# Graph attention with residual layer norm: counting marks without a mask, and the order of the last scalings

### What is the reference?

```python
h = x @ Wn.T + bn
e = edge_attr @ We.T + be
a = leaky_relu(sum((h[src] + e) * attn, -1), 0.01)
a = exp(a - segment_max(a, dst)[dst])
a = a / (segment_sum(a, dst)[dst] + 1e-16)
agg = relu(segment_sum(h[src] * a[:, None], dst))
y = x + agg
out = (y - mean(y)) / sqrt(var(y) + 1e-5)      # over the 256 values of a node
```

### What does the change do?

The one-hot array of high parts becomes block diagonal: a cleared array of 12 x 12 x 10, in which VectorE writes only the diagonal blocks. Twelve products of 120 x 16, accumulated in one place, take the place of one product of 120 x 192, and the mask, the reduction and their buffers are gone; VectorE places the edges straight from PSUM. OFFSET_AT, LAG and the last two steps of CALM and BRISK (the turning back of alpha) come one step later. From tile 336 the variances are made for 8 tiles at a time, up to 384. The fixed 24 steps between projection and scaling hold until step 352 (now 25); from there a tile is scaled as soon as its group's nmr is due, one a step by ScalarE and one by POOL, and from step 391 a third by VectorE.

```diff
--- before.py
+++ after.py
@@ -98,7 +98,7 @@
 HS, HT = SPAN // LOW, P // LOW
 MR_ROWS = MS * HS
 NM = (NT + MT - 1) // MT
-HOT_SLOT, COUNT_SLOT, MASKED_SLOT, EDGES_SLOT, SPREAD_SLOT, HAS_SLOT = 1, 3, 5, 6, 8, 10
+HOT_SLOT, COUNT_SLOT, EDGES_SLOT, SPREAD_SLOT, HAS_SLOT = 1, 3, 6, 8, 10
 
 WT_AT, CONT_AT, CONT_BACK_AT, TURN_AT, SRC_AT, PARTS_AT = 6, 10, 24, 8, 9, 11
 CHECK_AT, SCORES_AT, FLAG_AT, WEIGHTS_AT, ZERO_FIRST = 18, 21, 20, 2, 4
@@ -127,8 +127,8 @@
 
 
 
-CALM = (2, 3, 4, 5, 6, 7, 8, 9, 10, 11, 11, 12, 14, 15)
-BRISK = (1, 2, 2, 3, 3, 4, 5, 6, 6, 7, 7, 8, 10, 11)
+CALM = (2, 3, 4, 5, 6, 7, 8, 9, 10, 11, 11, 12, 15, 16)
+BRISK = (1, 2, 2, 3, 3, 4, 5, 6, 6, 7, 7, 8, 11, 12)
 PACE = [None] + [BRISK] * 5 + [CALM] * (NB - 6)
 DONE = [-1] + [first_use(START[k]) - LEAD_M - PACE[k][-1] for k in range(1, NB)]
 (TURN, Z, LEAKY, RUNMAX, SEGMAX, SHIFT, EXPO, RUNSUM, SEGSUM, DENOM, RECIP, ALPHA, BACK, COLUMNS) = (
@@ -162,29 +162,43 @@
 
 
 
-VGROUPS = [(t, VAR) for t in range(0, NT - VAR - 6, VAR)]
-VGROUPS += [(VGROUPS[-1][0] + VAR, 4), (VGROUPS[-1][0] + VAR + 4, NT - VGROUPS[-1][0] - VAR - 4)]
+VGROUPS = [(t, VAR) for t in range(0, 336, VAR)] + [(t, VAR // 2) for t in range(336, 384, VAR // 2)]
+VGROUPS += [(384, 4), (388, NT - 388)]
 SUMS_AT = [t + n + 2 for t, n in VGROUPS]
 SQUARE_AT = [t + n + 3 for t, n in VGROUPS]
 ROOT_AT = [t + n + 4 for t, n in VGROUPS]
-OFFSET_AT = [t + n + 7 for t, n in VGROUPS]
-LAG = VAR + 8
+OFFSET_AT = [t + n + (8 if n == VAR else 7 if n == VAR // 2 else 6) for t, n in VGROUPS]
+LAG = VAR + 9
 LAST_STEP = NT + LAG
+POOL_HELPS, DVE_HELPS = 352, NT
 
 
 def group_of(t):
     return next(v for v, (first, n) in enumerate(VGROUPS) if first <= t < first + n)
 
 
-def applied_by_dve(t):
-
-    return t >= NT - LAG and t % 2 == 1
-
-
-def applied(t):
-
-    by_dve = sum(applied_by_dve(i) for i in range(t + 1))
-    return t + 1 - by_dve, by_dve
+def scaling():
+
+
+    plan, t = {"act": {}, "pool": {}, "dve": {}}, 0
+    for step in range(LAST_STEP):
+        for who, since in (("act", 0), ("pool", POOL_HELPS), ("dve", DVE_HELPS)):
+            ready = OFFSET_AT[group_of(t)] + 1 if t < NT else LAST_STEP
+            if step < POOL_HELPS:
+                ready = max(ready, t + LAG)
+            if ready <= step and step >= since:
+                plan[who][step] = t
+                t += 1
+    assert t == NT
+    return plan
+
+
+SCALED = scaling()
+
+
+def scaled(who, t):
+
+    return sum(i <= t for i in SCALED[who].values())
 
 
 def stages(*parts):
@@ -243,7 +257,6 @@
         own_i = sb("own_i", [P, 1], I32)
         own_low_i = sb("own_low_i", [P, 1], I32)
         own_f = sb("own_f", [P, 1])
-        own_span = sb("own_span", [P, MS, LOW], BF16)
         own_tile = sb("own_tile", [P, MT], BF16)
         own_high = sb("own_high", [P, HT, LOW], BF16)
         ones_sq = sb("ones_sq", [P, P])
@@ -326,10 +339,9 @@
 
         G = sb("G", [P, RG, D])
         M = sb("M", [P, MR, SPAN])
-        hot_high = sb("hot_high", [P, MS, HS], BF16)
+
+        hot_high = sb("hot_high", [P, MS, MS, HS], BF16)
         hot_low = sb("hot_low", [P, MS, LOW], BF16)
-        counted = sb("counted", [P, MS, LOW], BF16)
-        edges_at = sb("edges_at", [P, LOW], BF16)
         edges_of = sb("edges_of", [P, HT, LOW], BF16)
         has_col = sb("has_col", [P, NM * MT])
         junk = sb("junk", [P, JUNK, D], BF16)
@@ -394,7 +406,7 @@
         R = [ps(f"R{i}", [P, 512]) for i in range(4)]
         pS = ps("pS", [P, 512])
         pC = ps("pC", [P, 512])
-        counts, has = pC[0:MR_ROWS, 0:MS * LOW], pC[:, MS * LOW:MS * LOW + MT]
+        counts, has = pC[0:MR_ROWS, 0:LOW], pC[:, MS * LOW:MS * LOW + MT]
 
         turning = [pC, A[0]]
         pe_terms = R[1][:, 0:NECH * 2]
@@ -446,6 +458,7 @@
         s_same = sem("s_same")
         s_neg = sem("s_neg")
         s_apply_dve = sem("s_apply_dve")
+        s_apply_pool = sem("s_apply_pool")
         s_srcidx = sem("s_srcidx")
         s_wrong = sem("s_wrong")
         s_flag = sem("s_flag")
@@ -637,10 +650,12 @@
 
             with sp.If(windows_fit(sp)):
                 for q in range(XGROUPS):
-                    by_act, by_dve = applied(min(XGROUP * (q + 1), NT) - 1)
-                    sp.wait_ge(s_apply, by_act)
-                    if by_dve:
-                        sp.wait_ge(s_apply_dve, by_dve)
+                    t = min(XGROUP * (q + 1), NT) - 1
+                    sp.wait_ge(s_apply, scaled("act", t))
+                    if scaled("pool", t):
+                        sp.wait_ge(s_apply_pool, scaled("pool", t))
+                    if scaled("dve", t):
+                        sp.wait_ge(s_apply_dve, scaled("dve", t))
                     for rows, at in group_parts(out, q):
                         sp.dma_start(rows, at).then_inc(s_xout[q % XSLOTS], 16)
                     if q >= 1 and q - 1 + XSLOTS < XGROUPS:
@@ -709,16 +724,14 @@
             pool.wait_ge(s_iota, 1)
             pool.affine_select(out=ident[:, :], in_=ident[:, :], compare_op=ALU.not_equal, fill=1.0,
                                base=0, pattern=[[-1, P]], channel_multiplier=1).then_inc(s_const, 1)
-            pool.memset(own_span[:, :, :], 1.0).then_inc(s_own, 1)
+            pool.memset(hot_high[:, :, :, :], 0.0).then_inc(s_own, 1)
             pool.memset(own_tile[:, :], 1.0).then_inc(s_own, 1)
-            for i, (mask, n, rest) in enumerate(((own_span[:, :, :], HS, [[0, LOW]]), (own_tile[:, :], HT, []))):
-                count = (MS, MT)[i]
-                pool.wait_ge(s_own, 2 + 2 * i)
-                pool.affine_select(out=mask, in_=mask, compare_op=ALU.is_ge, fill=0.0, base=0,
-                                   pattern=[[-n, count]] + rest, channel_multiplier=1).then_inc(s_own, 1)
-                pool.wait_ge(s_own, 3 + 2 * i)
-                pool.affine_select(out=mask, in_=mask, compare_op=ALU.is_ge, fill=0.0, base=n - 1,
-                                   pattern=[[n, count]] + rest, channel_multiplier=-1).then_inc(s_own, 1)
+            pool.wait_ge(s_own, 2)
+            pool.affine_select(out=own_tile[:, :], in_=own_tile[:, :], compare_op=ALU.is_ge, fill=0.0, base=0,
+                               pattern=[[-HT, MT]], channel_multiplier=1).then_inc(s_own, 1)
+            pool.wait_ge(s_own, 3)
+            pool.affine_select(out=own_tile[:, :], in_=own_tile[:, :], compare_op=ALU.is_ge, fill=0.0,
+                               base=HT - 1, pattern=[[HT, MT]], channel_multiplier=-1).then_inc(s_own, 1)
 
             pool.wait_ge(s_rowidx, 1)
             for k in range(TB):
@@ -773,6 +786,11 @@
                         pool.wait_ge(s_var_e, v + 1)
                         pool.tensor_tensor(rstd[:, group], var_e[:, group], power[:, 0:n], ALU.pow)\
                             .then_inc(s_rstd, 1)
+                    if t in SCALED["pool"]:
+                        tile = SCALED["pool"][t]
+                        pool.wait_ge(s_offset, group_of(tile) + 1)
+                        pool.tensor_scalar(X[:, tile % RX, :], X[:, tile % RX, :], rstd[:, tile:tile + 1],
+                                           nmr[:, tile:tile + 1], ALU.mult, ALU.add).then_inc(s_apply_pool, 1)
                 for i in range(RG // 4):
                     pool.wait_ge(s_gather[i], 16 * sum(g // 4 % (RG // 4) == i for g in range(NS)))
             with pool.Else():
@@ -934,8 +952,8 @@
                         evacuate(g)
                     if t + SEED_LEAD < NT:
                         seed(t + SEED_LEAD)
-                    if 0 <= t - LAG < NT and not applied_by_dve(t - LAG):
-                        apply(t - LAG)
+                    if t in SCALED["act"]:
+                        apply(SCALED["act"][t])
             with act.Else():
                 def sums_tile(t, n):
 
@@ -1023,8 +1041,10 @@
                 pe.wait_ge(s_hot, 2 * (m + 1))
                 if m:
                     pe.wait_ge(s_has, m)
-                pe.matmul(counts, hot_high[:, :, :], hot_low[:, :, :], start=True, stop=True,
-                          skip_group_check=True).then_inc(s_count, 1)
+                for i in range(MS):
+                    mm = pe.matmul(counts, hot_high[:, i, :, :], hot_low[:, i, :], start=(i == 0),
+                                   stop=(i == MS - 1), skip_group_check=True)
+                mm.then_inc(s_count, 1)
 
             def spread_counts(m):
 
@@ -1072,7 +1092,7 @@
                 mm.then_inc(s_proj, 1)
 
             with pe.If(windows_fit(pe)):
-                pe.wait_ge(s_own, 6)
+                pe.wait_ge(s_own, 4)
                 pe.wait_ge(s_WT, 1)
                 pe.wait_ge(s_srcidx, 1)
                 pe.wait_ge(s_cready, 5)
@@ -1395,26 +1415,20 @@
 
                 if m:
                     dve.wait_ge(s_count, m)
-                for i, to, n in ((0, hot_high, HS), (1, hot_low, LOW)):
-                    dve.tensor_tensor(to[:, :, :],
+                diagonal = hot_high[:, :, :, :].rearrange("p i j h -> p (i j h)")
```

(26 more changed lines are left out.)

### What did one profiled run look like?

One profiled execution on the slowest core, in us unless ns is written; L12 is line 12 of the kernel. 1 busy time (PEld: TensorE's weight loads), 2 busy tenths in 40 slices (PEclk: granted clock), 3 DMA queues, 4 the chain that ended last, 5 costly groups with the idle time before them and its releaser, 6 DMA issues.

```text
span 665.9 us, 12330 instructions
## 1 busy us (share of the span) xinstructions
PE 582.5 (87%) x3105; PEld 515.9 (77%) x3105; DVE 600.5 (90%) x2528; ACT 509.3 (76%) x1164; POOL 418.9 (63%) x370
## 2 busy tenths in 40 slices
PE   1589339899989989999999999999999999999990
PEld 1478228777878878788888879997998898899990
DVE  1599559999899999999999999999999999999874
ACT  3642015479879878799889879998998998999994
POOL 4257477777877868867877888786778780111102
PEclk9855559999999999999999999999999999999996
DMA  8978488236867867777768767887886886666647
GB/s 250 369 242 293 63 253 265 66 111 216 259 208 226 264 204 222 229 240 236 238 209 256 236 214 239 259 250 209 257 259 206 253 247 197 204 201 197 191 157 234
DMA packets 137264, 148.61 MB, mean 223 GB/s; under 512 B 13928, under 2 KB 125695, under 8 KB 137194
## 3 DMA queue, kind: packets, MB, share of 16 engines
q1 hardware_dynamic: 117070, 119.09, 57.2%
q0 software_dynamic: 15536, 26.45, 14.3%
q10 hardware_dynamic: 4588, 2.28, 1.2%
HBM read 111.51 MB, written 56.41 MB: 252 GB/s over the span
## 4 chain that ended last, share of the span: by engine, by line
DVE 43%; PE 28%; POOL 12%; issue 9%; DMA 4%; SPq 2%; ACT 1%; POOLq 0%; DVEq 0%
PE R L1070 18%; PE A L1060 9%; DVE junk L1165 8%; POOL G L745 8%; DVE X L1433 8%; DVE stats L1439 8%; DVE M L1391 6%; POOL rstd L774 4%; DVE X L1152 2%; DVE ea_own L1152 1%; DMA c_lin<-c_out 1%; SPq L595 1%; DMA dsw<-ds_table,win_i 1%; DVE rdenom L1373 1%; DVE edges_at L1410 1%
## 5 line engine op out<-in xcount | busy, mean ns | idle before, releaser
L1070 PE MATMUL R<-WT,AT 128*128 128x256 f32 x1564 | 405.0, 386 | 11.2 <-ACT AT L901 10.7
L745 POOL DMA_INDIRECT G<-in_x,srcidx x313 | 329.9, 1054 | 103.9 <-issue 84.1
L1070 PEld LDWEIGHTS R<-WT,AT 128*128 128x128 f32 x1564 | 275.0, 191 | 47.3 <-ACT AT L901 20.0
L910 ACT ACTIVATE R<-bn_all,has_col 128x256 f32<-128x256 f32 x391 | 186.8, 478 | 56.5 <-DVE X L1433 53.6
L916 ACT ACTIVATE X<-X,nmr,rstd 128x256 f32<-128x256 f32 x379 | 221.4, 587 | 4.1 <-DVE nmr L1474 4.1
L1060 PE MATMUL A<-M,G 128*128 128x160 f32 x1252 | 223.0, 301 | 0.7 <-DVE M L1391 0.7
L1060 PEld LDWEIGHTS A<-M,G 128*128 128x128 f32 x1252 | 205.7, 192 | 17.1 <-DVE M L1391 0.8
L1433 DVE SCALAR_TENSOR_TENSOR X<-R,X 128x256 f32<-128x256 f32 x391 | 160.7, 411 | 11.0 <-PE R L1070 10.8
L1439 DVE BATCH_NORM_STATS2 stats<-X 128x6 f32<-128x256 f32 x391 | 161.3, 412 | 0.0
L901 ACT COPY AT<-A 128x320 f32<-128x320 f32 x313 | 129.5, 414 | 23.7 <-PE A L1060 16.0
L774 POOL TENSOR_TENSOR rstd<-var_e,power 128x16 f32<-128x16 f32 (+2 forms) x26 | 74.3, 2858 | 107.8 <-DVE var_e L1468 104.9
(11 more groups left out here) (151 smaller groups left out, 264.6 us busy)
## 6 DMA issues: line engine op xcount, KB each, us to landing
X<-in_x SPq DMA_DIRECT2D x97, 512.0 KB, 5.5
out<-X SPq DMA_DIRECT2D x97, 512.0 KB, 3.6
X<-in_edge_attr SPq DMA_DIRECT2D x21, 320.0 KB, 7.2
ea_own<-in_edge_attr SPq DMA_DIRECT2D x18, 320.0 KB, 6.6
G<-in_x,srcidx POOLq DMA_INDIRECT x313, 4.3
ds_table<-in_dst ACTq DMA_DIRECT2D x1, 1552.0 KB
ds_table<-in_src SPq DMA_DIRECT2D x1, 1552.0 KB
c_table<-c_lin SPq DMA_DIRECT2D x1, 1296.0 KB
```

The costliest lines, as they stand in the source:

```text
L745: pool.indirect_dma_start(G[:, g % RG, :], None, x, bass.IndirectOffsetOnAxis(ap=srcidx[:, g:g + 1], axis=0), bounds_check=N - 1, oob_is_e ...
L910: act.activation(projected(t), bn_all[:, :], ACT.Copy, scale=has_col[:, t:t + 1])\
L1070: mm = pe.matmul(projected(t), AT[:, c, at:at + P], WT[:, c, :], start=False, stop=(c == KC - 1), skip_group_check=True)
```

### What were the times without the change?

| engine | busy us, whole span | share |
|---|---|---|
| TensorE products | 582.5 | 87% |
| VectorE | 600.5 | 90% |
| ScalarE | 509.3 | 76% |
| POOL | 418.9 | 63% |

### Did it help?

Run time went down by 0.99%.

The changed kernel took 660.06 us (median of 4 runs, 659.18 to 660.55) against 666.36 us before (4 runs in the same comparison): 0.9901 of the time, 95% interval 0.9886 to 0.9915. That is 6.3 us faster.

A forecast was written before the change was run, and what follows sets the result against it. VectorE and TensorE were taken as both near their limit where the counting changes, late scaling and bunched stores as the path at the end: 666.3 - 2.5 (middle) - 6.5 (end) = 657.3 us, range 651 to 664 us.

The forecast's parts named there:

- forecast side: Sign of the whole change: faster than the kernel before 0.87, within 0.2% 0.04, slower 0.09.
- The stages up to the last tile: Before the end: 4 us won by counting to 400 us, 2.5 lost in the last 100, about 1 saved by due steps; -2.5 us.
- the later due steps of nmr and alpha: Before the end: asking for nmr and alpha one step later was to save about 1 us, both together.
- The counting: Some 26 rounds: VectorE loses 0.83 us each, TensorE gains 0.5; 4 us won to 400 us, nothing to 550, then 2.5 lost.
- TensorE's waits for alpha: Before the end: alpha's later due step, counted with nmr's in one saving of about 1 us.
- The end would come 6.5 us nearer: After TensorE stops: about 15 tiles left to scale, not 24; last scaling 5.5 us earlier, at about 652.5 us; end 6.5 us earlier.
- The mechanism for the stores: At the end: late scaling bunches the stores; some 2 MB at 325 GB/s end 6 us behind TensorE's stop plus a landing.
- Reading of the end of TensorE: At the end of the kernel before: TensorE's last product ends at 647.3 us, the last scaling at 658.0 us.
- The strongest way to the other side: Counting on full TensorE: pairs don't overlap, 26 rounds of 1.2 us cost 31 us against 9 gained; 688 us; slower 0.09.

### Why the time came out near the forecast, and the terms behind it did not

The main cause of the 6.3 us: VectorE, the fullest engine from 150 to 550 us, needs less time for a tile, by two things. The first, and by the medians the larger, is the later due step of nmr. VectorE had waited 8.2 us in all for the power that POOL makes for each group of 16 tiles; POOL works through its list in order, and the power stood behind row gathers. With nmr alone due one step later the wait was 2.7 us and the kernel took 661.29 us, 0.9916 of the time (0.9899 to 0.9932): 5.5 us of waiting gone, 5.6 us of time gone. With alpha's step moved as well it was 659.65 us (0.9896). The second is the counting, which takes the mask and the reduction, 0.83 us a round, off VectorE: alone it took 661.68 us (0.9932), 4.5 us less.

VectorE did not stop waiting in the changed kernel: it is idle 7.9 us from 150 to 550 us, as against 8.1 before, and waits 6.8 us for the power. The shorter steps of the new counting raise that wait, to 13.3 us when only the counting is changed, and the later due steps bring it back, to 6.5 us in the kernel with both. That kernel, the changed one without its new end, took 657.80 us (0.9861). By the medians and ratios, the later due steps are thus worth 6.9 us alone and 4.7 on top of the counting; the counting is worth 4.5 us alone and 2.4 on top of the due steps; the intervals of the two alone (0.9869 to 0.9923 and 0.9910 to 0.9955) just overlap, so their order is likely and not certain. The new order of the last scalings gives nothing alone (1.0003) and costs about 2.7 us on top of the rest (0.9901 against 0.9861).

TensorE sets the other limit. The changed kernel is 11.0 us ahead at the 321st of 391 tiles and gives 3.3 us back over the last 70, where TensorE is full and the twelve products of a round cost it 0.60 us more than the single one did.

The kernel before, where POOL's queue holds up the power (chain of waits; start us, us, what):

```profile
361.86 1.14 POOL G L745
...
363.30 1.00 POOL G L745
...
365.67 3.16 POOL rstd L774
368.86 0.18 DVE nmr L1474
369.04 0.34 DVE stats L1439
```

POOL goes from gather to gather, then makes the power in 3.16 us, and only then can VectorE make nmr and go on.

Point by point:

- *The time, 657.3 us in a range of 651 to 664.* It came out at 660.06 us, inside and on the forecast side, but as a sum of two wrong terms of opposite sign: 2.5 us up to the last tile and 6.5 at the end were forecast, 7.7 less and 0.5 more were measured. That the sum came near is luck.
- *The stages up to the last tile would give 2.5 us.* They gave 7.7: from the first to the last tile added up, 551.5 us became 543.8. The step that failed is the worth of the later due steps of nmr and alpha, put at 1 us together without a sum. Moving both was worth 6.9 us, nmr alone 5.6. The waits view had shown VectorE idle 6.9 us for the power from 150 to 620 us, beside stretches in which VectorE was 97.7% busy; on an engine so full the wait counted in whole here.
- *The counting: 0.83 us a round off VectorE, 0.5 us a round onto TensorE; 4 us won up to 400 us, nothing to 550, 2.5 lost behind it, 1.5 us net.* The shape was right. TensorE's price was 0.60 us. With the counting alone changed, the first 321 tiles (to 551.5 us) took 6.0 us less and the last 70 took 3.5 us more, 2.5 net; by the timed runs it gained 4.5 us, some of it ahead of the first tile. So the term was too small by 1 to 3 us. The gain came although VectorE's wait for the power rose from 8.2 to 13.3 us, which the forecast did not foresee. With the mask and reduction dropped and the old single product kept, the kernel took 0.9861 of the time, so the twelve products take back 4.7 us of that relief.
- *TensorE's waits for alpha, part of the same 1 us.* Making alpha a step earlier took 8.2 us of waiting off TensorE behind the first batch and was worth 0.9 us (0.9986), so the miss is nmr's.
- *The end would come 6.5 us nearer.* It came no nearer: 15.4 us from the last tile to the end before, 15.9 after. The mechanism for the stores was sound: before, they moved bytes until 664.6 us, 14.1 us behind the last tile, and in the changed kernel until 652.7 us, 10.1 us behind it, 4.0 us nearer. But the step failed in its premise that the stores alone set the end. In no kernel here did the span end sooner than 9.5 us after POOL's last work. Before, that work ended at 655.2 us; 9.5 us on is 664.7, so with the end at 665.9 only some 1.2 us (an estimate from these figures) could be won by earlier stores. And the change gave POOL more to do there: its last power stands behind three scalings, and two more scalings follow, so that its work ends 6.4 us behind the last tile where it ended 4.7 us behind before. A power of 2.9 us added behind it, used by nobody, moved the end by 2.9 us against the last tile, with the last store bytes 8.7 us ahead of the end.
- *Reading of the end of TensorE.* The forecast took 647.3 us in the chain as TensorE's stop. It is where the chain leaves TensorE, two tiles early: the last tile was added up at 650.5 us. TensorE was busy until 650.45 us. That made the time to the last scaling look like 10.7 us, where it was 7.5, and with it the room to gain.
- *The strongest way to the other side, twelve pairs at 0.1 us each.* A pair took 51 ns, half of that, though the lines view gives a load 135 ns and a product 197 ns in flight: the pairs do overlap. The Trainium skill, page "TensorE: Matmul & The Clock Gate", section "LDWEIGHTS (loading the stationary operand)", puts a load at its column count over 1.2 in ns, 100 ns for 120 columns; this trace disagrees, as load and product together took 51 ns at the full granted clock.

### What carries over to other kernels?

Read a wait by whose it is: on the engine that was 98% busy, 5.5 us of idle time gone were 5.6 us won, while 8.2 us on an engine with room bought 0.9. Relief of an engine can be lost in its next wait: taking work off VectorE raised its wait for POOL from 8.2 to 13.3 us, and only with the later due step did most of the relief stay. Where a result is made by an engine that works through a list in order, asking for it one step later can be enough; making it sooner or faster was not tried here. At the end of a kernel, compare each engine's last work with the end of the span before moving work to another engine. Where the gap is the same in two kernels, suspect that engine, and add a little work behind its last to find out.

### What did the runs show of the hardware?

In three kernels the span ended 9.5 to 9.6 us after POOL's last work (655.70 to 665.3, 648.96 to 658.5, 648.28 to 657.8), and the end moved with it one to one when 2.9 us were added. The trace's own records have a DRAIN on POOL in this place: 9.38 us long in the changed kernel, 9.30 in the kernel before, and 12.22 with the added power of 2.90 us, the sum of the two. Where the stores ended last, as in the kernel before, the span ended 1.3 us behind their last bytes (664.55 to 665.85), and POOL had stopped 10.7 us ahead (655.2 to 665.9).

POOL scales a 128 x 256 tile in 560 ns (median of 29) where VectorE needs 406. VectorE's own scalings took 406 ns at the end of the kernel before. In the changed kernel two took 394 and 402 ns while POOL made no scaling, and two took 469 and 466 ns while POOL scaled (timeline of the changed kernel; the fourth, at 648.07 us, is not shown):

```profile
643.79 0.39 DVE L1495 TENSOR_SCALAR X<-X,rstd,nmr 128x256 f32<-128x256 f32 x1
...
645.35 1.67 POOL L792 TENSOR_SCALAR X<-X,rstd,nmr 128x256 f32<-128x256 f32 x3
...
645.58 0.47 DVE L1495 TENSOR_SCALAR X<-X,rstd,nmr 128x256 f32<-128x256 f32 x1
```

The two other kernels in which POOL scales have the same: 462 to 466 ns for two scalings each beside POOL's, 394 to 408 ns for the others. The Trainium skill, page "GPSIMD Engine Reference", section "Key points", has POOL share its SBUF interfaces with VectorE, with contention where VectorE's instruction is in a 2-port perf mode or reads two inputs from SBUF. Six scalings of some 60 to 70 ns more agree with contention; whether it is of this kind was not tried.
